# TensorE's order in two 16-head cross attentions: a score ahead of each pair of maximum's products, and the turn of the shifts inside a run of weightings

## The chip, the cores and the metric

One core of one Trainium2 chip runs the whole program. The metric is the device time of one execution in microseconds. Three runs of the kernel before took 509.45, 510.13 and 511.91 us, median 510.13 us.

## The reference, cut to what matters

The program is a stack of four layers, each a cross attention, a self attention (or a scan) and a feed-forward part, on x of 128 rows by 128 numbers and a context of 2048 rows by 128. The change touches the cross attentions of layers 1 and 2, stages `l1x` and `l2x`. Both have 16 heads of width 8:

```python
q = (Q @ Wq.T + bq).reshape(m, -1, H, HD)
k = (K @ Wk.T + bk).reshape(m, -1, H, HD)
v = (V @ Wv.T + bv).reshape(m, -1, H, HD)
energy = jnp.einsum('mqhd,mkhd->mhqk', q, k) * SCALE
if mask is not None:
    energy = jnp.where(mask == 0, jnp.float32(-1e+20), energy)
attn = jax.nn.softmax(energy, axis=3)
out = jnp.einsum('mhqk,mkhd->mqhd', attn, v)
```

(layer 1; layer 2 has no mask and no biases). Q has 128 rows, K and V come from the 2048 rows of the context.

## The kernel before, in words

The kernel writes each engine's instruction stream by hand. TensorE, VectorE (DVE), ScalarE (ACT), GpSimd (POOL) and the DMA queue of SyncE each carry out their own stream in order, and meet at semaphores: `then_inc` marks a result, `wait_ge` waits for one. Both stages come from one function, `cross` (L1343), called with `masked=True` for `l1x` and `masked=False` for `l2x`. The order of TensorE's work in it is the loop from L1545 on.

A softmax needs the maximum of each row before the exponential. The stage computes the scores twice. In one direction, queries by keys, it takes only the maximum. In the other, keys by queries, it takes the exponential, with the maximum already subtracted by a row of the query operand. The pieces are:

- **A pair**, `peak(k)` on TensorE (L1483 on; `k` from 0 to 31: head `h = k // 2`, half `a = k % 2` of the keys): two products of 512 columns, `banks<-keys,query_r` in the trace, into banks 0 and 1 (`a = 0`) or 2 and 3 (`a = 1`). It waits until VectorE has taken the maximum of pair `k - 2` out of the same banks. VectorE's `peak` (L1608, `peaks<-banks`, 128x1024) takes one maximum per pair.
- **Shifts**: after the eight maxima of four heads (a quad `q`), VectorE makes `lows` (L1616), GpSimd splits them (L1339, L1340: `shifts`), and TensorE turns them, `turn(q)`: one product `banks<-shifts` into partitions 96 to 127 of bank 6 (`q = 0`) or bank 1 (the others). So `turn(1)` and `turn(2)` also wait for the maximum of pair `8q + 8`, which frees bank 1. VectorE's `place(q)` (L1621, `query_r<-banks,shift_rows`) then writes them into the query operand. In VectorE's stream `place(q)` stands just ahead of the maximum of pair `8q + 9`.
- **A score**, `score(u)`, for `u` from 0 to 63 (quad `q = u // 16`, 128 keys each): one product of 512 columns, `banks<-query_r,keys`, into one of the three banks 4, 5, 6 (`4 + u % 3`, up to u = 47). It waits until ScalarE has read score `u - 3`, and for the first unit of a quad (u = 16, 32, 48) for `place(q)`.
- **An exponential** on ScalarE (L1695, `region<-banks`, 128x512), one per unit, into one of 16 places of `region`.
- **A weighting**, `weigh(u)`: exponentials times values, into bank 7; each unit is two products of 256 columns, which the trace shows as four MATMUL records `banks<-region,values` (128x256, output 32 columns wide). It waits for the exponential. After the last weighting of a quad VectorE's `take(q)` (L1628, L1629) reads bank 7 out; it stands ahead of the maximum of pair `8q + 22`. `fold(q)` adds the quads up.

The loop of six steps `d` issues, for each, **a group** of four pairs and eight scores (units `8(d+1)` to `8(d+1)+7`) and then **a run** of eight weightings (units `8d` to `8d+7`). There are 32 pairs; those from 14 on are in the loop, so groups 0 to 3 have four pairs each, group 4 has two (30 and 31) and group 5 none. `turn(q + 1)` stands ahead of the runs of even `d`, that is of runs 0, 2 and 4. Behind the loop a tail issues the rest of the scores, weightings and folds. In the text a run or group is named by its `d`.

Of the kernel before, what the change touches and what calls it, by code (L numbers as in the profile page):

```python
# [44 lines left out]
QUADS = H // 4  # L45
# [4 lines left out]
RUN = 8  # L50
# [64 lines left out]
def build(nc, dram, out, scratch):  # L115
    ctx = ExitStack()
    with ctx:
# [165 lines left out]
        def mm(o, lhsT, rhs, start=True, stop=True):  # L283
            return nc.tensor.matmul(o, lhsT, rhs, start=start, stop=stop)  # L284
# [1058 lines left out]
        def cross(tag, before, w, scale, masked, q_bias, v_bias, o_bias, pack):  # L1343
# [39 lines left out]
            def score_bank(u):  # L1383

                return 4 + u % 3 if u < final else (2, 3, 4, 5, 6)[(u - final) % 5]
# [3 lines left out]
            def two_banks(k):  # L1389

                return k % 4 if k in first else k % 2
# [7 lines left out]
            def turned(q):  # L1399
                return ps[96:128, 1 if q else 6, 0:P]  # L1400
# [7 lines left out]
            def _(pe):  # L1408
# [19 lines left out]
                def peak(k):  # L1428

                    h, a = k // 2, k % 2  # L1430
                    if h >= H:
                        return
                    if h % 4 == 0 and a == 0:
                        queries = G if h else V
                        pe.wait_ge(queries.sem, queries.at((tag, "q", h // 4)))
                    if k in first:
                        i = two_banks(k)
                        if h >= 2:
                            pe.wait_ge(VM.sem, VM.at((tag, h - 2, a)))
                        if a == 0:  # L1440
                            pe.wait_ge(AN.sem, AN.at((tag, h)))
                        if k == 2:
                            pe.wait_ge(V.sem, V.at((tag, "lowq", 1)))
                        low, high = (keys[0:SHOWN, 0, b * BANK:(b + 1) * BANK] for b in (2 * a, 2 * a + 1))
                        q = query_r[0:SHOWN, h * P:(h + 1) * P]
                        mm(ps[:, 2 * i + 1, :], query_off[0:SHOWN, h * P:(h + 1) * P], low, True, False)
                        mm(ps[:, 2 * i + 1, :], q, high, False, True).then_inc(PD.sem, PD.now((tag, k)))
                        mm(ps[:, 2 * i, :], q, low).then_inc(PS.sem, PS.now((tag, h, a)))
                        return
                    if h:  # L1450
                        pe.wait_ge(VM.sem, VM.at((tag, h - 2 if h == 4 and first else h - 1, a)))
                    if h % 4 == 1 and h > 4 and not a:
                        pe.wait_ge(VQ.sem, VQ.at((tag, h // 4 - 1)))
                    for b in (2 * a, 2 * a + 1):
                        m = mm(ps[:, b, :], query_r[0:SHOWN, h * P:(h + 1) * P],
                               keys[0:SHOWN, h // 4, b * BANK:(b + 1) * BANK])
                    m.then_inc(PS.sem, PS.now((tag, h, a)))

                def turn(q):

                    pe.wait_ge(GX.sem, GX.at((tag, q)))
                    if 0 < q < QUADS - 1:
                        pe.wait_ge(VM.sem, VM.at((tag, 4 * q + 4, 0)))
                    mm(turned(q), shifts[:, q % 2, :], ident).then_inc(PX.sem, PX.now((tag, q)))

                def score(u):

                    q, t = u // UNITS, u % UNITS
                    if t == 0:
                        pe.wait_ge(VQ.sem, VQ.at((tag, q)))  # L1470
                    if u == final:
                        pe.wait_ge(VM.sem, VM.at((tag, H - 1, 1)))
                    if before_it[u] is not None:
                        pe.wait_ge(AP_.sem, AP_.at((tag, before_it[u])))
                    mm(ps[:, score_bank(u), :], keys[0:SHOWN, q, t * P:(t + 1) * P],
                       query_r[0:SHOWN, 4 * q * P:4 * (q + 1) * P]).then_inc(PU.sem, PU.now((tag, u)))

                def weigh(u):

                    q, t = u // UNITS, u % UNITS  # L1480
                    if t == 0 and q:
                        pe.wait_ge(VO.sem, VO.at((tag, q - 1)))
                    pe.wait_ge(AP_.sem, AP_.at((tag, u)))  # L1483
                    for i in range(2):
                        j = 2 * (t % 2) + i
                        v = t * VW + (2 * q + i) * PW
                        o = u % HELD * BANK + 2 * i * P
                        m = mm(ps[32 * j:32 * j + 32, 7, 0:2 * P], values_t[:, v:v + 32], weighed[:, o:o + 2 * P],
                               t < 2, t >= KT_N - 2)
                    m.then_inc(PV.sem, PV.now((tag, u)))  # L1490

                def fold(q):

                    pe.wait_ge(VO.sem, VO.at((tag, q)))
                    m = mm(ps[:, 1, 0:P], quad_sums[:, 112 - 32 * q:240 - 32 * q], taken_quad(q), q == 0, q == QUADS - 1)
                    if q == QUADS - 1:
                        m.then_inc(T.sem, T.now(tag + ".sums"))
                    return mm(ps[:, 0, 0:P], quad_rows[:, 112 - 32 * q:240 - 32 * q], taken_quad(q), q == 0, q == QUADS - 1)
# [46 lines left out]
                for d in range(last // RUN - 2):  # L1545
                    q, c = d // 2, d % 2
                    for i in range(4):
                        peak(4 * d + LEAD + i)
                        score(RUN * (d + 1) + 2 * i)
                        score(RUN * (d + 1) + 2 * i + 1)  # L1550
                        if d == last // RUN - 3 and i == 1:
                            pe.wait_ge(VM.sem, VM.at((tag, H - 1, 1)))
                            for early_quad in range(QUADS - 2):
                                fold(early_quad)
                    if c == 0 and q + 1 < QUADS:
                        turn(q + 1)
                    for u in range(RUN * d, RUN * (d + 1)):
                        weigh(u)
                for half in range(2):
                    for u in range(last - RUN + 4 * half, last - RUN + 4 * half + 4):  # L1560
# [1676 lines left out]
```

## Time and profile before

| what | value |
|---|---|
| three runs, us | 509.45, 510.13, 511.91 (median 510.13) |
| span of the profiled execution, us | 509.5 (the only time the profile states of it) |
| TensorE matmul busy | 469.6 us, 92% of the span |
| VectorE busy | 329.2 us, 65% |
| ScalarE busy | 245.7 us, 48% |
| loop of `l1x`, first run to the tail | 95.06 to 125.97 us |
| loop of `l2x`, first run to the tail | 221.57 to 251.65 us |
| granted TensorE clock, both stages | full (1.00, 2.4 GHz) |

The profiled execution ends 0.6 us below the median of the runs and beside the lowest of them. In the timeline each line is one or more instructions of the same kind that follow each other: the start of the first, the time until the end of the last, the engine, the line, the operation, the names, the count, and in brackets how long the engine sat idle before it and what ended that. A product of 512 columns is shown about 0.40 us long, from its start until its result is there; the next one starts well before that.

### The profile page before, as it was taken

Reading aid. Unit: us, or ns where it says so; the run is one execution under the profiler, and the core shown is the slowest. Engines: PE = TensorE matmul, PEld = TensorE weight load, DVE = VectorE, ACT = ScalarE, POOL = GpSimd, SP = SyncE. Lnnn points to the kernel's source line nnn. Section 1 sums busy time; section 2 is a strip of 40 time slices with the busy share of each in tenths; the row PEclk is TensorE's granted clock in tenths of the full one; section 3 lists DMA queues with packets and bytes.
Section 4 is the critical chain, followed back from the end, with each engine's and each line's share of the span. In section 5 each row is a group of like instructions: output and inputs, shape, how many; then the busy total and the mean of one; then the engine's idle time right before and its main releaser. Section 6 shows DMA issues by size and latency. Waiting matters only on the chain.

```text
span 509.5 us, 10119 instructions
## 1 busy us (share of the span) xinstructions
PE 469.6 (92%) x4078; PEld 381.3 (75%) x4080; DVE 329.2 (65%) x809; ACT 245.7 (48%) x486; POOL 68.8 (14%) x152
## 2 busy tenths in 40 slices
PE   8988999999876898999989899889999999999897
PEld 6847885565563776756557789779989989989797
DVE  4676579987555935988326564376777877755644
ACT  6323446777401445666623246456566656532131
POOL 1230124000016121100023005400000000001000
PEclk9999999999997999999999999989999999999999
DMA  7908301920178543000037000000000000019000
GB/s 260 402 5 184 68 1 32 212 30 1 43 291 315 220 151 103 1 1 2 0 125 331 3 1 2 0 1 1 0 1 2 2 0 1 1 51 425 23 1 5
DMA packets 9070, 42.05 MB, mean 83 GB/s; under 512 B 2287, under 2 KB 4919, under 8 KB 6327
## 3 DMA queue, kind: packets, MB, share of 16 engines
q1 hardware_dynamic: 7297, 32.73, 19.6%
q0 software_dynamic: 1728, 8.68, 4.5%
q8 instruction: 32, 0.52, 0.4%
q14 instruction: 13, 0.11, 0.1%
HBM read 34.72 MB, written 0.08 MB: 68 GB/s over the span
## 4 chain that ended last, share of the span: by engine, by line
PE 65%; DVE 19%; issue 6%; ACT 4%; DMA 3%; POOL 2%; POOLq 0%; DVEq 0%; ACTq 0%
PE banks L284 59%; PE banks L287 7%; DVE peaks L1608 4%; DMA region<-in_tree_f,leaf_no 2%; DMA region<-in_tree_q,leaf_no 2%; ACT probs L2754 1%; DVE small L2672 1%; DVE probs L660 1%; DVE nmax L659 1%; DVE nmax L656 1%; ACT probs L681 1%; DVE xnT L407 1%; DVE region L1891 1%; DVE probs L1891 1%; DVE weights_lo L2682 1%
## 5 line engine op out<-in xcount | busy, mean ns | idle before, releaser
L1608 DVE TENSOR_REDUCE peaks<-banks 128x1 f32<-128x1024 f32 x56 | 66.2, 1218 | 3.6 <-PE banks L284 2.6
L284 PE MATMUL banks<-identb 128*128 128x128 bf16 x848 | 58.2, 220 | 1.1 <-DVE mv L379 0.6
L284 PEld LDWEIGHTS banks<-identb 128*128 128x128 bf16 x848 | 52.7, 99 | 3.5 <-DVE mv L379 0.9
L2672 DVE TENSOR_REDUCE small<-banks 128x1 f32<-128x1024 f32 x32 | 39.1, 1221 | 21.1 <-PE banks L284 20.8
L2754 ACT ACTIVATE probs<-banks,nmax,rooted 128x1024 f32<-128x1024 f32 x32 | 38.4, 1203 | 24.1 <-DVE nmax L2676 23.5
L287 PE MATMUL banks<-p_first,probs 128*128 128x128 f32 x320 | 45.2, 279 | 3.4 <-ACT probs L684 1.7
L2763 ACT CAST weights_hi<-banks 128x512 fp32r<-128x512 f32 x64 | 35.2, 590 | 25.8 <-PE banks L287 23.3
L2682 DVE TENSOR_TENSOR weights_lo<-banks,weights_hi 128x512 fp32r<-128x512 f32 x64 | 41.5, 682 | 7.7 <-ACT weights_hi L2763 7.7
L287 PEld LDWEIGHTS banks<-p_first,probs 128*128 128x128 f32 x320 | 37.0, 143 | 10.8 <-ACT probs L681 2.3
L1695 ACT ACTIVATE region<-banks,seen 128x512 f32<-128x512 f32 x64 | 37.9, 701 | 12.1 <-PE banks L284 12.1
L1695 ACT ACTIVATE region<-banks 128x512 f32<-128x512 f32 x64 | 33.3, 608 | 16.4 <-PE banks L284 16.0
L394 POOL TENSOR_TENSOR mv<-mv,half 128x1 f32<-128x1 f32 x12 | 6.6, 554 | 237.6 <-DVE mv L388 151.0
L284 PE MATMUL banks<-weights_hi,rows_hi 128*128 128x256 f32 x128 | 37.4, 292 | 0.7 <-DVE weights_lo L2682 0.7
L284 PE MATMUL banks<-weights_lo,rows_hi 128*128 128x256 f32 x128 | 36.2, 283 | 0.0
L284 PE MATMUL banks<-weights_hi,rows_lo 128*128 128x256 f32 x128 | 36.0, 281 | 0.0
L284 PE MATMUL banks<-xnT,region 128*128 128x128 f32 x266 | 33.8, 277 | 0.6 <-DVE xnT L407 0.4
L284 PEld LDWEIGHTS banks<-xnT,region 128*128 128x128 f32 x266 | 31.5, 191 | 1.5 <-DVE xnT L407 1.3
L284 PE MATMUL banks<-region,values 128*32 128x256 f32 x512 | 31.8, 382 | 0.0
L284 PE MATMUL banks<-ctx_hi,query_r 128*128 128x512 f32 x64 | 27.3, 426 | 3.8 <-ACT probs L2754 3.8
L284 PE MATMUL banks<-ctx_hi,query_lo 128*128 128x512 f32 x64 | 25.5, 399 | 0.0
L284 PE MATMUL banks<-ctx_lo,query_r 128*128 128x512 f32 x64 | 25.3, 396 | 0.0
L284 PEld LDWEIGHTS banks<-weights_hi,rows_hi 128*128 128x128 f32 x128 | 24.4, 191 | 0.9 <-DVE weights_lo L2682 0.9
(515 smaller groups left out, 921.9 us busy)
## 6 DMA issues: line engine op xcount, KB each, us to landing
region<-in_w_l2f SPq DMA_DIRECT2D x1, 4096.0 KB, 15.4
region<-in_w_l3f SPq DMA_DIRECT2D x1, 4096.0 KB, 13.5
region<-in_w_b SPq DMA_DIRECT2D x1, 3076.0 KB, 13.8
values<-in_ctx SPq DMA_DIRECT2D x2, 1024.0 KB, 7.7
region<-in_w_l0f SPq DMA_DIRECT2D x1, 2048.0 KB, 22.1
keys_l1x<-shared SPq DMA_DIRECT2D x8, 256.0 KB, 4.1
keys_l2x<-probsT SPq DMA_DIRECT2D x8, 256.0 KB, 4.8
region<-in_w_l3d SPq DMA_DIRECT2D x1, 2048.0 KB, 17.1
```

The lines of the kernel that those rows point to most:

```text
L284: return nc.tensor.matmul(o, lhsT, rhs, start=start, stop=stop)
L287: return nc.tensor.transpose(o, i, ident[0:n, 0:n])
L394: nc.gpsimd.tensor_tensor(mv[:, 3:4], mv[:, 2:3], half[:, 0:1], ALU.pow).then_inc(G.sem, G.now(tag + ".rstd"))
L407: nc.vector.tensor_copy(dst[0:n, :], ps[0:n, bank, 0:P]).then_inc(V.sem, V.now(tag + ".T"))
L656: vl(dve, nc.vector.tensor_reduce(m4, s, AX.X, ALU.max))
L1608: nc.vector.tensor_reduce(peaks[:, h // 4 % 2, i:i + 1], ps[:, 2 * a:2 * a + 2, :], AX.XY, ALU.max, negate=True).then_inc(VM.sem, VM.now(( ...
L1695: nc.scalar.activation(weighed[:, u % HELD * BANK:(u % HELD + 1) * BANK], ps[:, score_bank(u), :], ACT.Exp, scale=seen[:, 0:1] if masked e ...
L1891: m = nc.vector.tensor_tensor_reduce(w, x, w, 1.0, 0.0, ALU.mult, ALU.add, h[:, j:j + 1])
L2672: return nc.vector.tensor_reduce(small[:, half:half + 1], ps[:, 2 * half:2 * half + 2, :], AX.XY, ALU.max)
L2682: nc.vector.tensor_tensor(sides(g, c, weights_lo), turned(g, c).rearrange("p (a b) -> p a b", a=4), sides(g, c, weights_hi).bitcast(F32), ...
L2754: nc.scalar.activation(probs[:, g % 2, o:o + 2 * BANK], ps[:, 2 * half:2 * half + 2, :].rearrange("p a b -> p (a b)"), ACT.Exp, bias=nmax[ ...
L2763: nc.scalar.copy(sides(g, c, weights_hi), turned(g, c).rearrange("p (a b) -> p a b", a=4)).then_inc(A.sem, A.now((tag, "e", g, c)))
```

## The change

In the loop, each of the four steps of a group was pair, score, score, and is now score, pair, score. And `turn(q + 1)`, which stood ahead of a whole run, now stands between the run's fourth and fifth weighting. Nothing is added or taken away, no semaphore count changes, and the streams of the other engines stay as they are.

```diff
                     for i in range(4):
+                        score(RUN * (d + 1) + 2 * i)
                         peak(4 * d + LEAD + i)
-                        score(RUN * (d + 1) + 2 * i)
                         score(RUN * (d + 1) + 2 * i + 1)
                         if d == last // RUN - 3 and i == 1:
                             pe.wait_ge(VM.sem, VM.at((tag, H - 1, 1)))
                             for early_quad in range(QUADS - 2):
                                 fold(early_quad)
-                    if c == 0 and q + 1 < QUADS:
-                        turn(q + 1)
                     for u in range(RUN * d, RUN * (d + 1)):
+                        if u == RUN * d + RUN // 2 and c == 0 and q + 1 < QUADS:
+                            turn(q + 1)
                         weigh(u)
```

The first place is TensorE in `l1x`, the end of group 0 and the start of run 0. `keys_l1x,query_r` is half a pair, `query_r,keys_l1x` a score, `p_first,shifts` the turn, `region,values` half a weighting; `peaks_found` is a wait for a maximum, `units_weighted` for an exponential, `shifts_split` for GpSimd's shifts, `shifts_placed` for `place`. Before:

```order
L284 MATMUL banks<-keys_l1x,query_r 128x512 [waits peaks_found]
L284 MATMUL banks<-keys_l1x,query_r 128x512
L284 MATMUL banks<-query_r,keys_l1x 128x512 [waits units_weighted] x2
L284 MATMUL banks<-p_first,shifts 32x128 [waits peaks_found,shifts_split]
L284 MATMUL banks<-region,values 32x256 [waits units_weighted]
```

Of the change:

```order
L284 MATMUL banks<-keys_l1x,query_r 128x512 [waits peaks_found]
L284 MATMUL banks<-keys_l1x,query_r 128x512
L284 MATMUL banks<-query_r,keys_l1x 128x512 [waits units_weighted]
L284 MATMUL banks<-region,values 32x256 [waits units_weighted]
L284 MATMUL banks<-region,values 32x256
```

The last pair is followed by one score instead of two, and the run starts behind it with no turn ahead of it.

The second place is further on in the same run and into group 1. Before:

```order
L284 MATMUL banks<-region,values 32x256 [waits units_weighted]
L284 MATMUL banks<-region,values 32x256
L284 MATMUL banks<-keys_l1x,query_r 128x512 [waits shifts_placed,peaks_found]
L284 MATMUL banks<-keys_l1x,query_r 128x512
L284 MATMUL banks<-query_r,keys_l1x 128x512 [waits units_weighted,shifts_placed]
```

Of the change:

```order
L284 MATMUL banks<-p_first,shifts 32x128 [waits peaks_found,shifts_split]
L284 MATMUL banks<-region,values 32x256 [waits units_weighted]
L284 MATMUL banks<-region,values 32x256
...
L284 MATMUL banks<-query_r,keys_l1x 128x512 [waits units_weighted,shifts_placed]
L284 MATMUL banks<-keys_l1x,query_r 128x512 [waits shifts_placed,peaks_found]
L284 MATMUL banks<-keys_l1x,query_r 128x512
```

The turn stands four units into the run, with its two waits, and the first thing behind the run is a score, which waits for the placing, and then the pair.

## Rows read from the trace of the kernel before

**Rows 1.** The page: busy time of the engines, and the chain by engine.

```profile
PE 469.6 (92%) x4078; PEld 381.3 (75%) x4080; DVE 329.2 (65%) x809; ACT 245.7 (48%) x486; POOL 68.8 (14%) x152
...
PE 65%; DVE 19%; issue 6%; ACT 4%; DMA 3%; POOL 2%; POOLq 0%; DVEq 0%; ACTq 0%
```

**Rows 2.** Chain in order of time, `l1x`: start, length, what.

```profile
87.83 5.76 DVE peaks L1608 x5
...
95.06 12.95 PE banks L284 x95
```

**Rows 3.** Timeline of TensorE, `l1x`, end of group 0 to the end of run 1.

```profile
93.64 0.73 PE L284 MATMUL banks<-keys_l1x,query_r 105*128 105x512 f32 x2
94.20 0.63 PE L284 MATMUL banks<-query_r,keys_l1x 105*128 105x512 f32 x2
95.06 0.27 PE L284 MATMUL banks<-p_first,shifts 128*32 128x128 f32 x1 [0.22 <-DVE peaks L1608]
...
97.09 0.74 PE L284 MATMUL banks<-keys_l1x,query_r 105*128 105x512 f32 x2
97.67 0.63 PE L284 MATMUL banks<-query_r,keys_l1x 105*128 105x512 f32 x2
98.14 0.63 PE L284 MATMUL banks<-keys_l1x,query_r 105*128 105x512 f32 x2
...
100.33 0.69 PE L284 MATMUL banks<-keys_l1x,query_r 105*128 105x512 f32 x2
100.86 0.80 PE L284 MATMUL banks<-query_r,keys_l1x 105*128 105x512 f32 x2
101.58 1.93 PE L284 MATMUL banks<-region,values 128*32 128x256 f32 x32
103.45 0.74 PE L284 MATMUL banks<-keys_l1x,query_r 105*128 105x512 f32 x2
```

**Rows 4.** Timeline of VectorE and ScalarE, `l1x`, groups 1 and 2.

```profile
95.47 0.70 DVE L1621 TENSOR_TENSOR query_r<-banks,shift_rows 32x512 fp32r<-32x512 f32 x1 [0.56 <-PE banks L284]
97.87 4.62 DVE L1608 TENSOR_REDUCE peaks<-banks 128x1 f32<-128x1024 f32 x4 [0.44 <-PE banks L284]
98.10 4.73 ACT L1695 ACTIVATE region<-banks,seen 128x512 f32<-128x512 f32 x8 [2.10 <-PE banks L284]
...
104.26 2.34 DVE L1608 TENSOR_REDUCE peaks<-banks 128x1 f32<-128x1024 f32 x2
104.45 4.73 ACT L1695 ACTIVATE region<-banks,seen 128x512 f32<-128x512 f32 x8 [1.62 <-PE banks L284]
```

**Rows 5.** Timeline of TensorE, `l1x`: starts of runs 2, 3 and 4.

```profile
108.09 0.38 PE L284 MATMUL banks<-p_first,shifts 128*32 128x128 f32 x2
...
114.60 1.94 PE L284 MATMUL banks<-region,values 128*32 128x256 f32 x32
...
120.96 0.30 PE L284 MATMUL banks<-p_first,shifts 128*32 128x128 f32 x1
```

**Rows 6.** Timeline, `l2x`: starts of runs 0 to 4, and ScalarE's exponentials of group 1.

```profile
221.57 0.27 PE L284 MATMUL banks<-p_first,shifts 128*32 128x128 f32 x1 [0.22 <-DVE peaks L1608]
227.91 1.93 PE L284 MATMUL banks<-region,values 128*32 128x256 f32 x32
234.41 0.38 PE L284 MATMUL banks<-p_first,shifts 128*32 128x128 f32 x2 [0.21 <-DVE peaks L1608]
240.75 1.93 PE L284 MATMUL banks<-region,values 128*32 128x256 f32 x32
246.66 0.30 PE L284 MATMUL banks<-p_first,shifts 128*32 128x128 f32 x1
...
224.60 4.27 ACT L1695 ACTIVATE region<-banks 128x512 f32<-128x512 f32 x8 [2.37 <-PE banks L284]
```

**Rows 7.** Weight loads: the runs' group, us 95 to 134, and the first behind run 0.

```profile
L284 PEld LDWEIGHTS banks<-region,values 128*32 128x32 f32 x256 | 8.5, 110 | 4.8 <-issue 0.8 <-DVE shared L1629 0.4
...
97.09 0.30 PEld L284 LDWEIGHTS banks<-keys_l1x,query_r 105*128 105x128 f32 x2 [0.41 <-issue]
```

## The prediction

> **What bounds the kernel now.** I read four views. The page [rows 1] shows TensorE busy for 92% of the span and on 65% of the chain, so only what shortens TensorE's in-order stream, or a wait in it, counts. The chain in order of time [rows 2] shows who holds it up in these stages: up to the first run the maxima on VectorE, back to back, and then TensorE itself. The timeline of TensorE [rows 3] shows the pattern of group 1: it starts at 97.09, eight scores and four pairs take until 101.58, and then the run. The timelines of VectorE and ScalarE [rows 4] show that neither is saturated over a whole round (a group and its run). ScalarE does eight exponentials in 4.73 us and then sits idle 1.62 to 2.10 us; VectorE does four maxima in 4.62 us and idles too. Both idle while TensorE works off the run and then the first pair, and TensorE waits for them inside the group. They take turns at being the limit, and a round costs what it costs because none of them gets its next work early. What bounds the two stages is thus a cycle: run, first operands of the group, the paced part of the group, run.
>
> **Unit costs, all from rows.** Two scores take 0.47 (97.67 to 98.14), so a score 0.23 and a pair 0.47 [rows 3]. A product's result is there 0.40 after its start (two in 0.63). A run takes 1.87 (101.58 to 103.45), a run with a turn 2.03 (95.06 to 97.09), four units of it 0.93. The first product behind a run really starts some 0.10 later than shown, since its weights must come in first (the first half pair at 97.09 is followed by the other 0.34 later, not 0.23: 0.74 less 0.40). From the last score to the run 0.32 (the second score of 100.86 starts at 101.26, the run at 101.58). Maxima start 1.13 apart and last 1.22 ((4.62 - 1.22) / 3), and the fourth pair, which waits for the second maximum, starts 0.11 behind its end (97.87 + 1.13 + 1.22 = 100.22, row 100.33) [rows 3, 4]. Exponentials start 0.58 apart and last 0.70 in `l1x` ((4.73 - 0.70) / 7), 0.52 and 0.60 in `l2x` [rows 4, 6]; a score that waits for one starts about 0.13 behind its end. From the start of the turn to that of the placing 0.41, and the placing takes 0.70 (95.06, 95.47, 96.17) [rows 3, 4].
>
> **The change, part by part.** In the inside of a group nothing changes: pair, score, score, pair repeated is the same cycle as score, pair, score. It differs at the seams.
>
> *End of group 0, start of run 0.* The last pair starts at 93.64 and is paced by maxima, so it stays. Two scores followed it (94.20), then the turn waited for the maximum of pair 16 and started at 95.06 [rows 3]. Now one score follows, at 94.20, and the run starts 0.32 behind it: 94.52. Gain 0.54; the score taken out stands earlier, where TensorE waited for a maximum anyway, and costs nothing. If that cover were not there it would cost 0.23.
>
> *The turn, in the run.* It goes past four weightings, none of which needs it. It starts 0.93 into the run, at 95.45, when the maximum of pair 16 has long been read; so its wait costs nothing and no weighting queues behind it. Who waits for it is VectorE: `place` stands ahead of the next maximum in its stream. Placing starts at run + 0.93 + 0.41 and ends at run + 2.04; the next maximum starts 0.03 later, and the first one of the group behind it 1.13 later, at run + 3.20. In `l1x` that is 97.72, where it was 97.87 [rows 4]. The first score behind the run (u = 16, 32 or 48) waits for the placing as well, until run + 2.04, just as the run ends (2.03): with its load it starts at run + 2.14, and costs nothing beyond.
>
> *Odd groups (1 and 3).* The pair is now one score later, its result there at run + 2.14 + 0.23 + 0.23 + 0.40 = 3.00. VectorE is busy until 3.20, so VectorE sets the pace. The fourth pair starts 1.13 + 1.22 + 0.11 = 2.46 later; the one score left is 0.47 behind it, and the next run 0.32 behind that, 0.79 in all. Run to run 3.20 + 2.46 + 0.79 = 6.45.
>
> *Even group 2.* No placing stands in the way. The score starts at run + 1.87 + 0.10, the first maximum at 1.97 + 0.23 + 0.23 + 0.40 = 2.83, and the run 2.46 + 0.79 later: 6.08. ScalarE starts at 2.40 (it was 104.45 - 101.58 = 2.87 [rows 3, 4]), but its second exponential waits for the second score, 0.70 behind the first, not 0.58. The eighth score then may start at 2.40 + 0.12 + 4 x 0.58 + 0.70 + 0.13 = 5.67 and the run at 5.99, so VectorE still decides by 0.1.
>
> *Group 4.* Only two pairs, so ScalarE decides: 5.99 in `l1x`, and with its own exponentials 2.40 + 0.18 + 4 x 0.52 + 0.60 + 0.13 + 0.32 = 5.71 in `l2x`.
>
> *Sum for `l1x`.* Run 4 starts at 94.52 + 6.45 + 6.08 + 6.45 + 5.99 = 119.49, where it was 120.96 [rows 5]: 1.5 us. On the way run 1 stands at 100.97 (101.58), run 2 at 107.05 (108.09), run 3 at 113.50 (114.60). *Sum for `l2x`.* Run 0 gains the same 0.5 and starts at 221.03; run 4 at 221.03 + 6.45 + 6.08 + 6.45 + 5.71 = 245.72, where it was 246.66 [rows 6]: 0.9 us. Less than in `l1x`, since faster exponentials leave VectorE the pace already, and VectorE gains little. Behind run 4 the tail is unchanged: score 48 starts at run + 2.14, before at 2.03 + 0.10. No other stage changes, and no queue of DMAs is moved past anything; the loads behind each stage wait for its end and move with it.
>
> Together 2.4 us. Against the profiled execution 509.5 - 2.4 = 507.1. The median of the runs lies 0.6 above that execution, and the forecast is made for the median: 510.1 - 2.4 = **507.7 us**.
>
> **What the trace does not show** is a turn inside a run. At the head of a run it costs 0.16 (2.03 less 1.87 [rows 3]), which I take. The lower bound is nothing, the upper one a full break of the overlap, in the third rival. The run itself overlaps loads and products: 256 loads of 110 ns each would be 28 us end to end and take 8.5 [rows 7]. The Trainium skill, "TensorE: Matmul & The Clock Gate", Part 3, says that a weight load overlaps a matmul in flight only when their row groups differ. All products of a run use all rows, so by that rule the turn's load and the next weighting's would each wait for a product (0.27, the turn's length in the rows), 0.54 for each of six turns, 3.2 us, and the total would be 0.8 us slower than before, 510.9 us. By that rule a run could not take 1.87 us either, and the trace does not agree; what chance it has left is in that of the third rival.
>
> **The rivals.** *ScalarE sets the pace in `l1x`.* If VectorE's maxima follow more closely than I think, each of groups 1 to 4 gains the whole pair that stood ahead of its first score, 0.47, and runs 0 and 2 gain 0.54 each: 4 x 0.47 + 2 x 0.54 = 3.0 in `l1x`, with 0.9 in `l2x` 3.9, and 506.2 us. For it speak ScalarE's idle 1.62 to 2.10 us in each round; against it that pairs 1.13 apart already take the group [rows 4].
>
> *VectorE takes most of it back.* The placing comes 0.93 later in its run and the pair a score later in its group. If each of these pushes the maxima on beyond the working above (0.23 per group in the four groups with a pair behind a run, two stages), 8 x 0.23 = 1.8 of the 2.4 is lost where VectorE has no gap, more or less all but the starts of run 0: about 1.1 us gained, 509.0 us. For it speaks that I find VectorE the pace in three of four groups; against it the gap of 0.44 us that it has ahead of odd groups now.
>
> *The turn breaks the run: slower.* A change between wide products and those of 32 columns shows 0.41 us of idle loads [rows 7]. Should a turn inside the run drain the array on both sides at that price, a turn costs 0.82, six cost 4.9, and with the 2.4 gained the time is 512.6 us. It comes out slower than before from 0.40 per turn on, and by over 0.5% from 0.83. Against it: the turn has the run's own form (128 rows, 32 columns), and at the head of a run it follows on into weightings 0.11 later. The Trainium skill, "TensorEngine Tiling (Array Packing)", Key Properties, says that changing the tiling mode, not just the tile, drains the engine; a turn of the run's mode is by that no change, and the trace at the head of the run agrees.
>
> **How the numbers follow.** A measurement of this kernel can tell about 0.5%, 2.55 us, from no change: faster means below 507.6, which is 0.1 from my forecast. The forecast case has 0.57 and may miss by 0.6 either way, so a little under half of it is faster; ScalarE's case has 0.15, all of it faster; VectorE's 0.21, all within; the broken run 0.05, nearly all of it slower; 0.02 is left for what I have not seen. Faster 0.42, same 0.52, slower 0.06. The range takes in the forecast with its 0.6, ScalarE's case and VectorE's, with 0.5 of room above: 506.2 to 509.5.
>
> **What would show it.** In the profile after: run 0 of `l1x` begins with weightings about 0.88 behind the last pair's start (was 1.42), with no wait for `peaks` ahead of the turn in any run; ScalarE's first exponential of an even group comes 2.4 behind the run's start (was 2.87); run to run near 6.45, 6.08, 6.45, 6.0 in `l1x`, where it was 6.52, 6.51, 6.51, 6.36; the score behind an even run may show a short wait for `query_r` L1621. Runs still 2.03 long say that the turn fits in; 2.4 or more would be the third rival. Wrong I would be if the odd rounds were not shorter at all, or if a stage behind, where TensorE waits for gathers, swallowed what was gained.

## The result, and the profile after

Twenty runs of each kernel side by side: 508.31 us median with the change (506.62 to 511.15), 510.81 before (508.57 to 513.86). The ratio is 0.9956 with a 95% interval of 0.9938 to 0.9975, so the change saves 2.2 us, and at least 1.3 and at most 3.2 (the medians are 2.5 apart).

One execution scatters by 5 us, more than the change is worth. So the spans of the two profiles say little: 509.3 us after, 509.5 before. The page after, where [rows 1] has the same lines of before:

```profile
PE 469.9 (92%) x4080; PEld 381.6 (75%) x4080; DVE 329.6 (65%) x809; ACT 246.9 (48%) x486; POOL 68.8 (14%) x152
...
PE 68%; DVE 16%; issue 6%; ACT 3%; DMA 3%; POOL 2%; POOLq 0%; DVEq 0%; ACTq 0%
```

TensorE's share of the chain rose from 65 to 68% and VectorE's fell from 19 to 16%. Inside the two stages the trace is far steadier than the span: a second profile of the change repeats the stretches measured below within 0.02 us. Timeline of TensorE after, `l1x`, the end of group 0 to group 1 and the starts of runs 1 to 4; it answers to [rows 3, 5]:

```profile
93.39 0.73 PE L284 MATMUL banks<-keys_l1x,query_r 105*128 105x512 f32 x2
93.96 0.40 PE L284 MATMUL banks<-query_r,keys_l1x 105*128 105x512 f32 x1
94.28 1.28 PE L284 MATMUL banks<-region,values 128*32 128x256 f32 x19
95.19 0.38 PE L284 MATMUL banks<-p_first,shifts 128*32 128x128 f32 x2
95.39 1.05 PE L284 MATMUL banks<-region,values 128*32 128x256 f32 x13
96.37 0.50 PE L284 MATMUL banks<-query_r,keys_l1x 105*128 105x512 f32 x1
...
99.88 0.73 PE L284 MATMUL banks<-keys_l1x,query_r 105*128 105x512 f32 x2
100.45 0.40 PE L284 MATMUL banks<-query_r,keys_l1x 105*128 105x512 f32 x1
100.77 1.93 PE L284 MATMUL banks<-region,values 128*32 128x256 f32 x32
...
106.94 1.28 PE L284 MATMUL banks<-region,values 128*32 128x256 f32 x19
...
113.44 1.93 PE L284 MATMUL banks<-region,values 128*32 128x256 f32 x32
...
119.45 1.28 PE L284 MATMUL banks<-region,values 128*32 128x256 f32 x19
```

The run begins 0.89 behind the last pair, where it was 1.42, and neither of the runs 0 and 2 starts with a wait for a maximum. A round is the time from the start of one run to that of the next; it holds one group, and is called odd or even by that group, so the four rounds are those of groups 1 to 4. They take 6.49, 6.17, 6.50 and 6.01 us (before 6.52, 6.51, 6.51, 6.36). VectorE and ScalarE in the same stretch, answering to [rows 4]:

```profile
95.61 0.70 DVE L1621 TENSOR_TENSOR query_r<-banks,shift_rows 32x512 fp32r<-32x512 f32 x1 [0.94 <-PE banks L284]
96.34 5.75 DVE L1608 TENSOR_REDUCE peaks<-banks 128x1 f32<-128x1024 f32 x5
103.64 2.36 DVE L1608 TENSOR_REDUCE peaks<-banks 128x1 f32<-128x1024 f32 x2
...
96.91 4.86 ACT L1695 ACTIVATE region<-banks,seen 128x512 f32<-128x512 f32 x8 [1.74 <-PE banks L284]
103.17 4.85 ACT L1695 ACTIVATE region<-banks,seen 128x512 f32<-128x512 f32 x8 [1.40 <-PE banks L284]
```

Placing starts later (1.33 behind the run's start, before 0.41), and then five maxima follow without a gap: before there was 0.44 of idle time ahead of the last four. ScalarE starts group 2 at run + 2.40, before at run + 2.87.

`l2x`, two rows of the kernel before, the end of group 0 with its last pair:

```profile
220.14 0.74 PE L284 MATMUL banks<-keys_l2x,query_r 105*128 105x512 f32 x2
220.72 0.63 PE L284 MATMUL banks<-query_r,keys_l2x 105*128 105x512 f32 x2
```

And after, the last pair of group 0 and the five runs:

```profile
221.09 0.73 PE L284 MATMUL banks<-keys_l2x,query_r 105*128 105x512 f32 x2
...
221.98 1.28 PE L284 MATMUL banks<-region,values 128*32 128x256 f32 x19
...
228.47 1.93 PE L284 MATMUL banks<-region,values 128*32 128x256 f32 x32
...
234.66 1.28 PE L284 MATMUL banks<-region,values 128*32 128x256 f32 x19
...
241.15 1.93 PE L284 MATMUL banks<-region,values 128*32 128x256 f32 x32
...
246.79 1.28 PE L284 MATMUL banks<-region,values 128*32 128x256 f32 x19
```

Rounds are 6.49, 6.19, 6.49, 5.64 (before 6.34, 6.50, 6.34, 5.91 [rows 6]): here the odd rounds got longer, by 0.15 each. I measure a stage from the last pair of group 0 to the start of run 4. That is 27.32 us before and 26.06 after in `l1x`, and 26.52 and 25.70 in `l2x`. The two stages gained 1.26 and 0.82, **2.1 us together**, and the runs say 2.2. Half of it (0.53 and 0.54) is the earlier run 0.

### The profile page after: what moved, and what is told of

Its sections match the earlier page's. It is cut to its first block, busy times and chain, and to the rows that moved or that the text cites. A ratio compares the mean times of both kernels' runs of the same rounds, so it can differ in the third digit from the quotient of the medians.

```text
span 509.3 us, 10121 instructions
## 1 busy us (share of the span) xinstructions
PE 469.9 (92%) x4080; PEld 381.6 (75%) x4080; DVE 329.6 (65%) x809; ACT 246.9 (48%) x486; POOL 68.8 (14%) x152
## 4 chain that ended last, share of the span: by engine, by line
PE 68%; DVE 16%; issue 6%; ACT 3%; DMA 3%; POOL 2%; POOLq 0%; DVEq 0%; ACTq 0%
PE banks L284 62%; PE banks L287 7%; DMA region<-in_tree_f,leaf_no 2%; DVE peaks L1608 2%; DMA values<-in_tree_k,leaf_no 2%; ACT probs L2754 1%; DVE small L2672 1%; DVE probs L660 1%; DVE nmax L659 1%; DVE nmax L656 1%; ACT probs L681 1%; DVE region L1891 1%; DVE weights_lo L2682 1%; DVE xnT L407 1%; POOL region L1808 1%
## 5 line engine op out<-in xcount | busy, mean ns | idle before, releaser
L284 PEld LDWEIGHTS banks<-region,values 128*32 128x32 f32 x512 | 16.2, 109 | 13.4 <-ACT region L1695 2.6
```

## The experiments

Each kernel's four rounds (run 0 to run 4) and the whole stretch from the last pair of group 0 to run 4, and from there to the tail's first run, all from its timeline:

| kernel | `l1x` rounds | stretch | to tail | `l2x` rounds | stretch | to tail |
|---|---|---|---|---|---|---|
| before | 6.52 6.51 6.51 6.36 | 27.32 | 5.01 | 6.34 6.50 6.34 5.91 | 26.52 | 4.99 |
| the change | 6.49 6.17 6.50 6.01 | 26.06 | 5.03 | 6.49 6.19 6.49 5.64 | 25.70 | 5.03 |
| e1 score alone | 6.36 6.70 6.33 6.00 | 26.81 | 5.01 | 6.33 6.69 6.36 6.00 | 26.81 | 4.99 |
| e2 turn alone | 6.73 6.35 6.72 6.36 | 27.29 | 5.03 | 6.72 6.21 6.72 5.91 | 26.69 | 5.03 |
| e3 turn behind 3 | 6.43 6.17 6.44 5.99 | 25.92 | 5.03 | 6.45 6.18 6.42 5.66 | 25.59 | 5.04 |
| e4 turn behind 7 | 7.17 6.17 7.18 5.99 | 27.41 | 5.70 | 7.16 6.15 7.18 5.64 | 27.03 | 5.71 |
| e5 short exponentials | 6.49 6.17 6.49 5.64 | 25.69 | 5.01 | 6.49 6.18 6.50 5.63 | 25.69 | 5.02 |
| e6 half maxima | 6.34 6.12 6.32 6.00 | 25.57 | 5.03 | 6.07 5.86 6.08 5.66 | 24.46 | 5.02 |
| e7 turn twice | 6.71 6.18 6.71 6.00 | 26.49 | 5.25 | 6.72 6.17 6.72 5.64 | 26.14 | 5.23 |
| e8 before, half maxima | 6.53 6.35 6.54 6.36 | 27.03 | 5.01 | 6.10 5.90 6.10 5.91 | 25.08 | 4.99 |
| e9 turn behind 2 | 6.43 6.16 6.45 5.99 | 25.93 | 5.03 | 6.44 6.16 6.43 5.66 | 25.59 | 5.03 |
| e10 and group 4 | 6.44 6.16 6.44 5.88 | 25.82 | 5.02 | 6.42 6.17 6.43 5.44 | 25.36 | 5.36 |
| e11 and run 4's turn | 6.42 6.19 6.42 5.89 | 25.82 | 5.02 | 6.42 6.16 6.44 5.44 | 25.36 | 5.01 |
| e12 the change again | 6.50 6.17 6.50 6.01 | 26.08 | 5.02 | 6.48 6.17 6.50 5.63 | 25.68 | 5.01 |

The change's two profiles agree within 0.02 in the stretch, so a difference of 0.1 here is a difference. e5 to e8 were run once each, and are read by their traces alone.

### The score's order alone (e1), the turn's place alone (e2)

e1 is the kernel before with:

```diff
+                        score(RUN * (d + 1) + 2 * i)
                         peak(4 * d + LEAD + i)
-                        score(RUN * (d + 1) + 2 * i)
```

> Only the groups' order changed (score, pair, score); the turn stays ahead of the run. Measured from the start of group 0's last pair to the start of run 4: before 27.3 us in l1x and 26.5 in l2x, with the whole change 26.1 and 25.7. Theory A (VectorE's maxima set the pace, and the two parts need each other): run 0 still waits for the maximum of pair 16, even groups end in the same wait ahead of their turn, odd rounds get shorter (6.24), the one that ends in run 2 longer (6.65): 0.5 less in l1x and 0.1 more in l2x, so 0.4 us of the 2.1 in all. Theory B (the score's order is the whole gain, since it feeds ScalarE a pair earlier): 1.3 less in l1x and 0.8 in l2x, all of 2.1.

e2 is the kernel before with:

```diff
-                    if c == 0 and q + 1 < QUADS:
-                        turn(q + 1)
                     for u in range(RUN * d, RUN * (d + 1)):
+                        if u == RUN * d + RUN // 2 and c == 0 and q + 1 < QUADS:
+                            turn(q + 1)
```

> Only the turn moved to the middle of the run; pair, score, score as before. Theory A: run 0 starts 0.3 earlier, but the placing is later by 0.6 and the pair, which stands first behind the run, waits for it and for VectorE: odd rounds 6.7 instead of 6.5, so nothing in l1x (27.3) and 0.3 us slower in l2x (26.8). Theory B2 (the turn's wait was the gain: 0.5 at run 0 and 0.5 at run 2 of each stage): 26.3 in l1x, 25.5 in l2x, 2 us in all.

e1 took 0.51 off `l1x` and added 0.29 to `l2x`: 0.2 us gained. e2 took 0.03 off and added 0.17: 0.1 lost. In time both are the kernel before: ratios 0.9988 (0.9962 to 1.0015) and 0.9992 (0.9963 to 1.002). Theory A had gains of 0.5 and -0.1 for e1, where the loss in `l2x` came out three times as large, and 0 and -0.3 for e2. Theories B and B2, each 2 us, fell. **Alone, one half is worth 0.2 us and the other costs 0.1, and together they are worth 2.1 us.** The timeline of e1 shows why, TensorE at the end of group 0 of `l1x`:

```profile
93.27 0.73 PE L284 MATMUL banks<-keys_l1x,query_r 105*128 105x512 f32 x2
93.83 0.40 PE L284 MATMUL banks<-query_r,keys_l1x 105*128 105x512 f32 x1
94.69 0.27 PE L284 MATMUL banks<-p_first,shifts 128*32 128x128 f32 x1 [0.46 <-DVE peaks L1608]
```

With one score fewer behind the last pair, the turn only waits longer for the same maximum: 0.46, before 0.22 [rows 3]. The score was moved out of a place where it covered that wait. And the timeline of e2, the same place, the end of group 1, and VectorE:

```profile
93.84 0.62 PE L284 MATMUL banks<-query_r,keys_l1x 105*128 105x512 f32 x2
94.40 1.28 PE L284 MATMUL banks<-region,values 128*32 128x256 f32 x19
...
99.99 0.73 PE L284 MATMUL banks<-keys_l1x,query_r 105*128 105x512 f32 x2
100.56 0.63 PE L284 MATMUL banks<-query_r,keys_l1x 105*128 105x512 f32 x2
...
95.72 0.70 DVE L1621 TENSOR_TENSOR query_r<-banks,shift_rows 32x512 fp32r<-32x512 f32 x1 [1.18 <-PE banks L284]
96.45 5.75 DVE L1608 TENSOR_REDUCE peaks<-banks 128x1 f32<-128x1024 f32 x5
```

The run starts 1.13 behind the last pair, 0.3 earlier than before. The placing starts 1.32 behind the run (1.33 with the change) and five maxima follow in 5.75 us, just as with the change, and the last pair of group 1 starts 5.59 behind the run (5.60). But behind that pair two scores still stand ahead of the next run and not one, which comes 1.14 later, where it is 0.89 with the change (99.88 to 100.77). So once VectorE sets the pace, a score behind the last pair is paid in full: the odd rounds cost 6.7 us and not 6.5.

### Where the turn stands (e3, e4, e9)

The one line in the change that differs is `u == RUN * d + RUN // 2`: `RUN * d + 3` in e3, `+ 7` in e4, `+ 2` in e9.

> The whole change, with the turn one unit earlier (behind three weightings). Theory A: the placing and every maximum behind it come 0.23 earlier, and odd rounds go from 6.5 to 6.25, the rest stays; run 4 starts 0.45 us earlier in each stage than with the change, 0.9 us in all. Rival (ScalarE sets the pace of the odd groups): nothing changes, odd rounds 6.5. Rival (the maximum of pair 16 is not yet read then): a wait for peaks ahead of the turn, and the gain is smaller.

> The whole change, with the turn three units later (behind seven weightings). Theory A: everything behind the placing comes 0.69 later: odd rounds 7.1 to 7.2, even rounds unchanged (6.15), and the first score of the tail 0.7 later: 2.1 us per stage slower than the change, 4 us in all, 2 us slower than before. Rival (the placing has room on VectorE): under 1 us slower than the change.

e4 gave its numbers: odd rounds 7.17, 1.35 us lost in each stage's stretch and 0.7 in each tail, 4.0 in all. The ratio to the kernel before is 1.0039 (1.001 to 1.0068), 2.0 us slower than before. The other places of the turn can't be told from the change by time: 0.9965 (0.9941 to 0.9989) in e3, 0.9958 (0.9926 to 0.999) in e9. e4's timeline at group 1 shows who was waited for:

```profile
96.90 0.50 PE L284 MATMUL banks<-query_r,keys_l1x 105*128 105x512 f32 x1 [0.61 <-DVE query_r L1621]
```

e3 did not. Odd rounds are 6.43 and not 6.25, and a stage gains 0.1 over the change, not 0.45. VectorE's placing started 1.15 behind the run's start, where one unit less should have given 1.10, and its maxima now had gaps again (five in 5.86 us, not 5.75). Something else had taken over. e9 was to tell which:

> The whole change, with the turn behind two weightings instead of four. Behind three, the placing started 0.62 us after the turn's first product, not 0.42, and came only 0.1 earlier than behind four. Theory Q (products of a run finish in order, and an even unit uses the first two column groups, an odd one the other two, so a turn behind an even unit finishes with that unit; a turn behind an odd one 0.42 after its start): behind two the placing starts 0.88 behind the run's start (behind four 1.33, behind three 1.15), and VectorE no longer paces odd groups; ScalarE and TensorE do, with odd rounds of 6.35 to 6.43 in l1x and l2x, 0.1 to 0.25 us less per stage than the change. Rival (the placing's time is linear in the units ahead of it, and the odd group is held by the pair's result alone): odd rounds as behind three, 6.43 to 6.45. Rival (the maximum of pair 16, read 0.4 after the run's start, is now late): a wait for peaks ahead of the turn and a longer run.

Timeline of e9, TensorE and VectorE, `l1x`:

```profile
94.59 0.64 PE L284 MATMUL banks<-region,values 128*32 128x256 f32 x8
95.12 0.27 PE L284 MATMUL banks<-p_first,shifts 128*32 128x128 f32 x1
...
96.72 0.50 PE L284 MATMUL banks<-query_r,keys_l1x 105*128 105x512 f32 x1
...
95.53 0.70 DVE L1621 TENSOR_TENSOR query_r<-banks,shift_rows 32x512 fp32r<-32x512 f32 x1 [0.56 <-PE banks L284]
96.26 1.22 DVE L1608 TENSOR_REDUCE peaks<-banks 128x1 f32<-128x1024 f32 x1
97.72 4.62 DVE L1608 TENSOR_REDUCE peaks<-banks 128x1 f32<-128x1024 f32 x4 [0.24 <-PE banks L284]
```

Placing is now over 0.49 before the first score, which no longer waits for it, and VectorE idles 0.24 for the pair's result. The rival was right with its rounds of 6.43 to 6.45. It was right on the placing too: this starts 0.94, 1.15, 1.33 and 2.01 behind the run's start with two, three, four and seven units ahead of it, near to even steps (0.18 to 0.23 a unit), where theory Q had 0.88 for two units. What holds the odd group is the pair's own result, and that comes late because the run with the turn takes 2.13 us (94.59 to 96.72), where one without takes 1.86 (e9's run 1). An even round, without a turn, takes 6.16, just those 0.27 less. So from four units down to two the limit passes from VectorE's placing to the length of the run. The first score behind the change's run 0 starts at 2.09, 0.06 behind the end of the placing (2.03), as it does in e4 (0.05), where TensorE waits for it. So with the change the longer run lies hidden under the wait for the placing.

### Who sets the pace (e5, e6, e8)

e5 is the change with:

```diff
-                                         scale=seen[:, 0:1] if masked else scale).then_inc(AP_.sem, AP_.now((tag, u)))
+                                         scale=scale).then_inc(AP_.sem, AP_.now((tag, u)))
```

> The whole change, but l1x's exponentials take a constant scale as l2x's do, instead of the one read from the mask's tile: it leaves out the mask of l1x, and each exponential takes 0.60 us instead of 0.70. Theory A (VectorE paces groups 1 to 3, ScalarE only group 4): in l1x rounds 6.49, 6.17, 6.50 stay as they are within 0.05 and the last goes from 6.01 to 5.75. Rival (ScalarE paces l1x): all rounds of l1x get shorter, by 0.2 to 0.5 each.

e6 (on the change) and e8 (on the kernel before) with:

```diff
-                        nc.vector.tensor_reduce(peaks[:, h // 4 % 2, i:i + 1], ps[:, 2 * a:2 * a + 2, :], AX.XY, ALU.max,
+                        nc.vector.tensor_reduce(peaks[:, h // 4 % 2, i:i + 1], ps[:, 2 * a:2 * a + 1, :], AX.XY, ALU.max,
```

> The whole change, with each maximum of L1608 taken over 512 numbers instead of 1024 (it leaves out half of the keys from the subtracted maximum): 0.69 us instead of 1.22. Theory A: VectorE no longer paces, ScalarE and TensorE do: rounds of l1x go from 6.49, 6.17, 6.50, 6.01 to 6.27, 6.10, 6.27, 6.0, and of l2x to 6.06, 5.90, 6.06, 5.72; the run-up to run 0 gets 1 us shorter. The little that is left to gain in the even rounds (0.07 in l1x) says that ScalarE stands close behind. Rival (ScalarE paced l1x all along): l1x unchanged.

> The kernel before, with the same half maxima as e6. Theory A: without VectorE's pace the order of the groups is worth more in the even and last rounds (ScalarE gets its first score a pair earlier): rounds of l1x 6.43, 6.32, 6.43, 6.32 against e6's 6.27, 6.10, 6.27, 6.0, 0.7 to 0.9 from run 0 to run 4, as much as with whole maxima. Rival (VectorE takes most of the gain back): with half maxima the change would be worth 4 x 0.47 = 1.9 us from run 0 to run 4.

e5 settles ScalarE for the change: with its exponentials 0.1 shorter, groups 1 to 3 of `l1x` took 6.49, 6.17 and 6.49, as in the change, and only group 4 moved, by 0.37 and more than the 0.26 expected, to the 5.64 that `l2x` has. e6 settles VectorE: with half the work per maximum the odd rounds fell to 6.33 in `l1x` (6.27 expected) and 6.07 in `l2x`. In `l2x` the even ones fell too, from 6.18 to 5.86; in `l1x` only to 6.12 (6.10 expected with ScalarE as the next limit; its eight exponentials follow each other without a gap there, 4.86 us). Timeline of e8, VectorE, group 1 of `l1x`:

```profile
97.04 0.69 DVE L1608 TENSOR_REDUCE peaks<-banks 128x1 f32<-128x512 f32 x1 [0.24 <-PE banks L284]
98.08 0.69 DVE L1608 TENSOR_REDUCE peaks<-banks 128x1 f32<-128x512 f32 x1 [0.34 <-PE banks L284]
```

VectorE waits for every pair there, and yet the odd rounds of `l1x` are 6.53 and 6.54, as in the kernel before (6.52 and 6.51), and group 4's is 6.36 in both. So in `l1x` VectorE's maxima did not set the pace of these rounds before the change. ScalarE did, as far as the unit costs say: before, it starts 3.04 behind run 0 (95.06 to 98.10 [rows 3, 4]), and four exponentials, one more, the score and the run add 4 x 0.58 + 0.70 + 0.13 + 0.32 = 3.47, which gives 6.51. With the score ahead of the pair it starts at 2.63 (94.28 to 96.91), and the same sum with the second exponential 0.12 later gives 6.22. So ScalarE has room, and the pace passes to VectorE, at 6.49. In `l2x`, with its shorter exponentials, VectorE had the odd rounds already (6.34, and 6.10 in e8), and there a placing 0.92 later makes them longer. The expectation for e8 (6.43, 6.32, 6.43, 6.32) was 0.1 short in the odd rounds.

If VectorE had been what ate most of the gain, the change would now be worth 1.9 us from run 0 to run 4 of `l1x`. It is worth 25.78 - 24.78 = 1.0 (e8 to e6), against 0.73 with whole maxima; in `l2x` 24.01 - 23.67 = 0.34 against 0.28. So VectorE takes some 0.3 us in `l1x`, no more. The rest of the 1.9 is not there without it either, and by e6 and e8 it lies with ScalarE and TensorE.

### The price of a turn in a run (e7)

```diff
+                    mm(turned(q), shifts[:, q % 2, :], ident)
                     mm(turned(q), shifts[:, q % 2, :], ident).then_inc(PX.sem, PX.now((tag, q)))
```

> The whole change, with the product of each turn issued twice in a row to the same place (only the second marks it done). It measures a turn inside a run. My term: 0.16 to 0.2 per turn, so a run with it 2.2 us instead of 2.09 from first weighting to first score, with the second product's own 0.1 to 0.2; odd rounds 0.1 to 0.2 longer, since the placing is as much later. Rival (a turn breaks the run's overlap): 0.5 or more per turn, 2.6 us per such run.

Timeline of e7, TensorE and VectorE (whose lines are numbered one higher here), run 0 of `l1x`:

```profile
94.73 1.07 PE L284 MATMUL banks<-region,values 128*32 128x256 f32 x16
...
96.07 1.03 PE L284 MATMUL banks<-region,values 128*32 128x256 f32 x10
97.03 0.50 PE L284 MATMUL banks<-query_r,keys_l1x 105*128 105x512 f32 x1
...
96.27 0.70 DVE L1622 TENSOR_TENSOR query_r<-banks,shift_rows 32x512 fp32r<-32x512 f32 x1 [1.16 <-PE banks L284]
```

The second product costs 0.22 in each odd round, and in the tail's 5.25 (5.03). The first score starts 2.30 behind the run (94.73 to 97.03), but that is not the length of the run: it waits for the placing, over at 96.97. The run by itself is read to the end of its last weighting: 1.93 without a turn, 2.16 with the change (94.28 to 96.44), 2.37 here (94.73 to 97.10). So the first turn costs 0.23 and the second 0.21. That is over the 0.1 to 0.2 expected, and far from the 0.5 of the rival. In e9, behind two units, the turn costs 0.27 by either measure. The overlap of the run holds, as the weight loads of e9's run 0 say in one line:

```profile
95.12 1.19 PEld L284 LDWEIGHTS banks<-region,values 128*32 128x32 f32 x24
```

Those are 24 loads of 110 ns, 2.6 us end to end, in 1.19, right behind the turn's own.

### A better order (e10, e11), and the change once more (e12)

e10 is e9, with group 4 (`d == last // RUN - 4`) as score, score, pair. e11 puts the turn of run 4 back:

```diff
-                        if u == RUN * d + 2 and c == 0 and q + 1 < QUADS:
+                        if u == RUN * d + (4 if d == 4 else 2) and c == 0 and q + 1 < QUADS:
```

> As e9, and group 4 alone has score, score, pair instead of score, pair, score. My working said that with one score ahead of the pair the second exponential starts 0.70 behind the first, not 0.58 (l1x) or 0.52 (l2x). Theory A (ScalarE paces group 4): the last round goes from 6.01 to 5.9 in l1x and from 5.64 to 5.5 in l2x, 0.25 us in all, and the two maxima, a score later, hold nobody. Rival (the last score's place on TensorE sets it): no change. Against the kernel before the sum would be 2.5 to 3 us.

> As e10, with the turn of run 4 back behind four weightings. In e10 that turn waited 0.65 us in l2x for GpSimd's shifts, since the last maxima came a score later, and score 48 came late by 0.33. Theory: behind four units the shifts are there (0.78 behind the run's start against 0.93), rounds stay 6.43, 6.16, 6.43, 5.88 (l1x) and 5.44 (l2x), and from run 4 to the tail's first run it is 5.03 again in l2x, not 5.36. From the last pair of group 0 to the tail's first run 30.8 in l1x and 30.4 in l2x, where the kernel before has 32.3 and 31.5 and the change 31.1 and 30.7: 2.6 us less than before, 0.6 less than the change. Rival (the placing ends too late for score 48 with the turn at four): 5.1 to 5.2.

e10's last round fell to 5.88 and 5.44, as ScalarE's pace said (5.99 and 5.66 in e9), but the expectation that the later maxima hold nobody was wrong: in `l2x` the way to the tail grew by 0.33. Weight loads of e10, run 4 of `l2x`:

```profile
244.06 0.16 PEld L284 LDWEIGHTS banks<-region,values 128*32 128x32 f32 x8 [0.24 <-issue]
244.87 0.11 PEld L284 LDWEIGHTS banks<-p_first,shifts 128*32 128x32 f32 x1 [0.65 <-POOL shifts L1340]
```

The turn at two units waited 0.65 us for shifts that a later maximum had made late, and six weightings queued behind it. In e11 it waits 0.20 and holds nothing up (5.01), and the stretches are 0.26 and 0.32 shorter than in e12, the change's profile of the same series. By its trace e10 is 2.3 us below the kernel before up to the tail, not the 2.5 to 3 expected, and its ratio was 0.9955 (0.9923 to 0.9986). e11 had a median of 506.98 us and a ratio of 0.9945 (0.9921 to 0.9969). The change in the same series had 508.63 us and 0.995 (0.993 to 0.997). By time alone the two can't be told apart; by the trace e11 is 0.6 us shorter, and it is the order that I would keep.

> The change once more, beside e11 on one chip. The stages give the same rounds as in its first profile (6.49, 6.17, 6.50, 6.01 and 6.49, 6.19, 6.49, 5.64) within 0.03, whatever the span; the span differs by what lies between the stages, where gathers are waited for (from the last fold of l1x to run 0 of l2x it took 86.0 us in the kernel before, 87.9 in the change's first profile, 84.9 in e3). Theory (chance, not the change): it lies between 84.9 and 88.0 again, and not at 87.9 by rule. Rival (the change moves the gathers into a worse place): 87.5 or more again.

The rounds came back within 0.02. From the last fold of `l1x` to run 0 of `l2x` it took 85.2 us, not 87.9, so the change does not put the gathers in a worse place by rule (the kernel before had 86.0). Over the fourteen profiles this stretch took 84.5 to 88.0, in no order that follows the edits.

## Why the prediction was right

The forecast was 507.7 us for a median before of 510.1, that is 2.4 less. Measured: 2.2 less by the runs and 2.1 by the traces. In the twenty runs the kernel before is at 510.8, 0.7 above the median that the forecast started from, and the change at 508.3. Point by point:

- **Run 0.** The prediction had it 0.88 behind the last pair, without a wait. It is 0.89 in `l1x` and in `l2x`. Right, and e1 and e2 show that it takes both halves: one takes away the second score, the other the wait that stood behind it.
- **The turn in the run.** No wait for `peaks`, right wherever the turn stands inside the run. The cost was sized at 0.16 from the head of a run; it is 0.23 with the change, 0.27 in e9, and 0.21 for e7's second product. It did no harm in the sum only because the placing is waited for until the same moment, which is luck in part. The bound "nothing" was wrong, the third rival (0.82) far off.
- **Odd groups.** 6.45 from VectorE's placing; measured 6.49 and 6.50. e6 (6.33, 6.07) shows VectorE as the pace, e4 the placing (0.23 more per unit). Right, with the reservation that e3 and e9 found: the pair's result was put at 3.00, 0.20 ahead of VectorE; in e9 VectorE takes it up at 3.13, 0.06 ahead of the change's 3.19, and so a turn one unit earlier gained next to nothing.
- **The step from the last pair to the run.** It was sized at 0.47 + 0.32 = 0.79, and measures 0.89 in group 1 (99.88 to 100.77) and 0.84 in group 2 (106.10 to 106.94). A pair that waited for a maximum is followed by the next product 0.57 later (99.88 to 100.45), not 0.47. In group 1 0.06 of it comes back, as the pair starts 5.60 behind the run and not 5.66.
- **Even group 2.** 6.08; measured 6.17 and 6.19. This was mis-sized by 0.1: the first maximum started at 2.87 behind the run and not 2.83, and from there to the next run it took 3.30 and not 3.25, which is the step above.
- **Group 4.** 5.99 and 5.71, measured 6.01 and 5.64. e5 and e10 confirm ScalarE and its late second exponential.
- **The sum.** 1.5 and 0.9 by the prediction, 1.26 and 0.82 measured: 0.3 too much, 0.04 to 0.05 in each odd round and 0.1 in each round of group 2; group 4 adds 0.02 in `l1x` and gives 0.07 back in `l2x`. The way to the tail is 0.02 and 0.04 longer as well, and was put at no change.
- **The rivals.** ScalarE as the pace in `l1x` fell with e5, though it had been the pace of the odd rounds before the change. VectorE taking most of it back is 0.3 us in `l1x` and 0.06 in `l2x` (e6 and e8), where its own price was 1.8 us, and its time of 509.0 went by 1.3. The broken run fell with e7. The Trainium skill, "TensorE: Matmul & The Clock Gate", Part 3, has a weight load overlap a product in flight only when their row groups differ, by which the change had been 0.8 us slower. The traces do not agree: the loads of one run overlap (24 of 110 ns in 1.19 us in e9) though all its products use all rows.

The chance of 0.42 that the gain passes 0.5% is neither borne out nor refuted: the interval reaches from 0.25 to 0.62%.

## What to carry to other kernels

Where three in-order engines feed each other, the work behind a burst is worth ordering by who starves first. In groups 1 to 3 here that was one item for each engine ahead of a second for any; in group 4, which ScalarE paces alone, two scores first were better (e10). A wait and the filler that covers it are moved together, since here neither alone was worth more than 0.2 us of the 2.1. And where a whole run scatters by 1%, measure from one marker in the trace to another inside the stage: it repeats to 0.02 us here, and shows in one profile what forty runs of the whole kernel can barely tell.

## What the hardware showed beside that

The time from the turn's recorded start to the placing on VectorE depends on whether the number of units ahead is even or odd. Behind two units it is 0.41 us (95.12 to 95.53), behind four 0.42, but behind three 0.62 and behind seven 0.67 (95.48 to 96.15 in e4). Timeline of e3, TensorE and VectorE:

```profile
95.10 0.27 PE L284 MATMUL banks<-p_first,shifts 128*32 128x128 f32 x1
...
95.72 0.70 DVE L1621 TENSOR_TENSOR query_r<-banks,shift_rows 32x512 fp32r<-32x512 f32 x1 [0.77 <-PE banks L284]
```

An even unit writes the first 64 partitions of bank 7 and an odd one the other 64; the turn writes partitions 96 to 127. Measured from the run's start the placing comes in nearly even steps, so it is rather the recorded start that is early behind an odd number, by one unit: 0.53 behind three as behind two. It may be that its columns are free then, while it is done only with the products issued ahead of it. These starts are modelled, and no run here was made for it alone, so this reading stays open.

The other thing is one source of the scatter. The stretch between the stages of the first profile after had 20 products take 4.10 us that took 2.68 before and 2.69 in e12. Windows of us 194 to 198 of the change's first profile:

```profile
194.00:198.00 4.00, 3.96 (x21) 3.95 (x22) 2.15 (x8) 1.74 (x4) 0.00 (x0) 0.58 0.00 0
```

The granted clock (the last figure but two) is 0.58, mostly the lower level of 1.2 GHz, behind a wait of 8.57 us for a gather. In the four microseconds ahead of these products TensorE was busy for 2.04. In the kernel before and in e12 the clock is 1.00 through the same products, behind waits of 8.17 and 8.25 us, with 2.46 and 2.37 us busy ahead of them. That is 1.4 us of the 2.7 by which this stretch differed between the two profiles of one and the same kernel. What made the clock fall in the one and not in the others is not shown.
